# A recommendation tower on one core: tables first, swapped halves at the spread, five tiles of rows gathered by SyncE

## The chip, the cores and the metric

The program runs on one core of one Trainium2 chip. The metric is the device time of that core in microseconds (us), the median of several executions. Before the change it is 396.85 us.

## The reference

For each of 2048 samples, 26 rows of 128 numbers are looked up in 26 tables. With the dense row they make 27 vectors; the 351 products of pairs of them, and the dense row again, go through three layers.

```python
e = jnp.stack([tbl_0[ids[:, 0]], ..., tbl_25[ids[:, 25]]], axis=1)   # [2048, 26, 128]
combined = jnp.concatenate([e, r_dense_x[:, None, :]], axis=1)       # [2048, 27, 128]
interact = jnp.einsum('bfd,bgd->bfg', combined, combined)[:, TRIU_I, TRIU_J]
h = jnp.concatenate([interact, r_dense_x], axis=1)
h = jnp.maximum(h @ W_top1 + b_top1, 0.0)                            # 479 -> 512
h = jnp.maximum(h @ W_top2 + b_top2, 0.0)                            # 512 -> 256
y = h @ W_top3                                                       # 256 -> 1
```

## The kernel before, in words

The 2048 samples are 16 tiles of 128, taken in 8 superblocks `s` of two tiles `t`; (s, t) names a tile below. Each engine has its own program, and semaphores join them. The order on each engine is the order in which the code is written.

**Two ways to look up.** Eight of the tables of 1000 rows (`ONEHOT`) are kept in SBUF as a high and a low part (`table_hi`, `table_lo`). VectorE compares the row numbers (`ids_all`) with 0 to 7 (`build`, L879, eight compares for a table `k`) and TensorE multiplies the tables by the result (`lookup_part`, L445). The other 18 tables are gathered: GpSimd issues one indirect DMA for a table and a tile (`gather`, L395), 18 in a tile, tile after tile. TensorE turns what lands (`rows_fill`, L472) in six groups; the list `GROUPS` says which tables are in which. Group 4 is tables 21, 23 and 25; group 5 is table 4 alone, whose gather is the last of its tile. ScalarE drains the groups to `features`.

**Tiles by row.** Table 21 is left out of GpSimd's list for tile 1 of superblocks 3, 5 and 7 (`by_row`). SyncE gathers those 128 rows one by one into one of two places of `rows_by_row` (`load_rows`, L356 to L360): a batch is one load of 16 row numbers into registers (L356), then 16 DMAs of one row of 512 bytes (L360). `rows_fill` waits until all 128 rows of its tile have landed. In `load_rows` a tile that reuses a place waits for the tile that had it.

**SyncE's loop.** For each (s, t) from (1, 0) on: wait until group 5 of (s-1, t) is drained, load the dense rows of (s, t) (L313), then in `spread_ids` wait until VectorE has built half of superblock s's compares, and spread the row numbers of superblock s+1 for the half that is now free from DRAM to 125 partitions (L337), and then `load_rows`. The spread of half t for superblock s+1 waits for the build of table 3 (t = 0) or 7 (t = 1) of superblock s.

**TensorE's loop.** For each superblock: `rows_fill` for (s, 0), group 0 to 5, with the first layer of the superblock before; products of pairs for (s, 0) (`gram`, L501) with the lookups of tables 0 to 3 for superblock s+1 between them; `rows_fill` for (s, 1) with the second layer; products for (s, 1) with the lookups of tables 4 to 7. `build` runs at most two tables ahead of the lookups.

**Start.** SyncE loads all row numbers at once (`gather_ids`, L308, which releases GpSimd), then once more in six pieces in an order in which the tiles of superblocks 1, 4 and 7 are swapped (`ids_raw`, L310), then the eight tables (L321, L322). VectorE casts the numbers to fp16 (L1015), TensorE transposes them (L679), and ScalarE copies them to `ids_rows` and `row_ids` (L703). They are swapped since `features` has a ring of three slots, in which the second tile of those superblocks lies before the first (`first_tile`).

Of the kernel before, what the change touches and what calls it, by code (L numbers as in the profile page):

```python
# [19 lines left out]


def dlrm_tower(nc, dense, ids, tables, w1, b1, w2, b2, w3, out):
    fp32, f32r = mybir.dt.float32, mybir.dt.float32r
    fp16, i32 = mybir.dt.float16, mybir.dt.int32
    ALU = mybir.AluOpType
    ACT = mybir.ActivationFunctionType

    P = 128
# [26 lines left out]

    ROW_BATCH = 16
    BY_ROW, BY_ROW_BLOCKS = 21, [3, 5, 7]

    def by_row(s, t, f):
        return f == BY_ROW and t == 1 and s in BY_ROW_BLOCKS  # L60

# [67 lines left out]
    with ctx:  # L129
# [12 lines left out]
        rows_by_row = sb("rows_by_row", [P, 2, D], fp32)  # L142
        minus_row = sb("minus_row", [P, 1], fp32)
        ident = sb("ident", [P, P], fp32)
        ident16 = sb("ident16", [P, P], fp16)
# [8 lines left out]
        slots_flat = [features[:, i].rearrange("p c f -> p (c f)") for i in range(RING)]  # L154
        ids_raw = slots_flat[0][:, 0:TILES * NF].bitcast(i32).rearrange("p (t f) -> p t f", t=TILES)
        ids_half = slots_flat[0][:, TILES * NF:TILES * NF + SB // 2].bitcast(fp16).rearrange("p (t k) -> p t k", t=2)[:, :, 0:SUPER * NT]
        scratch = sb("scratch", [P, RING * SB + 2 * ZC * ZK], fp32)
# [49 lines left out]

        ids_loaded = sem("ids_loaded")
        gather_ids_loaded = sem("gather_ids_loaded")
# [59 lines left out]
        def ids_half_of(half):  # L269
            return ids_all[0:RP, half * NL // 2:(half + 1) * NL // 2].rearrange("p g j c -> p (g j) c")  # L270

        def last_tile(s, t):
            return s * 2 + t == TILES - 1
# [15 lines left out]

        ID_RUNS = []  # L290
        for phase in range(RING):
            for t in range(2):
                count = len(range(phase, SUPER, RING))
                at, tile = 2 * phase + t, 2 * phase + (t if first_tile(phase) == 0 else 1 - t)
                stop = 2 * RING * (count - 1) + 1
                ID_RUNS.append((slice(at, at + stop, 2 * RING), slice(tile, tile + stop, 2 * RING)))

        def run_of(fs):
# [6 lines left out]
        def _(sp):  # L305
            ids_v = ids.rearrange("(p t) f -> p t f", t=TILES)

            sp.dma_start(gather_ids[:, :, :], ids_v).then_inc(gather_ids_loaded, 16)  # L308
            for at, tiles in ID_RUNS:
                sp.dma_start(ids_raw[:, at, :], ids_v[:, tiles, :]).then_inc(ids_loaded, 16)  # L310

# [21 lines left out]
            def spread_ids(u, half):  # L333

                sp.wait_ge(onehot_built, (u - 1) * NO + (half + 1) * HALF)
                row = ids_dram[u * NT + half * HALF:u * NT + (half + 1) * HALF, :]
                sp.dma_start(ids_half_of(half), bass.AP(row.tensor, row.offset, [[0, RP], [SB, HALF], [1, SB]])).then_inc(ids_spread[half], 16)  # L337

# [8 lines left out]

            def load_rows(s, quarter):

                n = BY_ROW_BLOCKS.index(s)  # L350
                if n >= 2:
                    wait_drained(sp, BY_ROW_BLOCKS[n - 2], ROWT[1][ROW_GROUP])
                k = s * NT + NO
                place = 1 if first_tile(s % RING) == 0 else 0
                for c in range(quarter * P // 4, (quarter + 1) * P // 4, ROW_BATCH):
                    _, numbers = nc.values_load_multi_w_load_instructions(  # L356
                        row_ids[k:k + 1, place, c:c + ROW_BATCH], engines=[mybir.EngineType.SP],
                        min_val=0, max_val=tables[BY_ROW].shape[0] - 1, skip_runtime_bounds_check_because="row numbers lie within their table")
                    for j, number in enumerate(numbers):
                        sp.dma_start(rows_by_row[c + j:c + j + 1, n % 2, :],  # L360
                                     tables[BY_ROW][bass.ds(number, 1), :]).then_inc(rows_by_row_loaded[n % 2], 16)

            sp.wait_ge(row_ids_ready, 1)
            for s in range(1, SUPER):
                for t in range(2):

                    wait_drained(sp, s - 1, ROWT[t][-1])
                    load_dense(t, s * 2 + t)
                    if s < SUPER - 1:
                        spread_ids(s + 1, t)  # L370
                        load_rows(BY_ROW_BLOCKS[(s - 1) // 2], 2 * ((s - 1) % 2) + t)
            sp.wait_ge(y_ready, SUPER + 1)
# [38 lines left out]
        def _(pe):  # L411
# [43 lines left out]
            def rows_fill(s, t, g):  # L455
# [10 lines left out]
                for j, f in enumerate(GROUPS[g]):  # L466
                    src = rows[:, t, SLOTS.index(f), :]
                    if by_row(s, t, f):
                        n = BY_ROW_BLOCKS.index(s)
# [231 lines left out]
        def _(act):  # L701
# [84 lines left out]
            def superblock(s, phase):  # L786
# [32 lines left out]
                else:  # L819
# [7 lines left out]

            act.wait_ge(rows_numbered, 1)
            act.wait_ge(ids_transposed, 1)

            act.wait_ge(ids_rows_zeroed, 1)
            copy(ids_rows[0:SUPER * NT, :].rearrange("k (t q j) -> k t j q", j=4, q=QUADS),
                 idsp.rearrange("k (t j q) -> k t j q", j=4, q=QUADS)).then_inc(ids_ready, 1)
            copy(row_ids[:, :, :], idsp.rearrange("k (t c) -> k t c", t=2)).then_inc(row_ids_ready, 1)
            for k in range(NO):

                if k in AT:
                    drain_ids(0, AT.index(k))
                act.wait_ge(table_loaded[k], 32)
                copy(table_hi[:, k], table_raw[k]).then_inc(hi_ready, 1)  # L840
                if k in (3, 5):

                    drain_lookup(0, 0, k // 2 - 1)
# [13 lines left out]
        def _(dve):  # L857
            def build(s, k):
# [6 lines left out]
                if s == 0:  # L865
                    if j == 0:
                        wait_drained(dve, 0, ("ids", g))
                elif k % HALF == 0:
                    dve.wait_ge(ids_spread[k // HALF], s * 16)
# [139 lines left out]
            dve.memset(grams[:, :, :], 0.0).then_inc(grams_zeroed, 1)  # L1009
            zero_pads(1)  # L1010
            dve.memset(h1[:, :, :], 0.0).then_inc(w1z_zeroed, 1)
            dve.memset(h2[:, :, :], 0.0).then_inc(w1z_zeroed, 1)
            dve.wait_ge(ids_loaded, 16 * len(ID_RUNS))
            for k, f in enumerate(ONEHOT + [BY_ROW]):
                last = dve.tensor_copy(ids_half[:, :, k::NT], ids_raw[:, :, f].rearrange("p (s t) -> p t s", t=2))  # L1015
            last.then_inc(ids_cast, 1)

# [36 lines left out]
```

## Time and profile before

| | |
|---|---|
| device time, 3 runs | 396.52 to 397.24 us, median 396.85 us |
| the profiled execution | 396.85 us; span from its first to its last instruction 395.1 us, so 1.8 us lie around the span |
| TensorE | matmuls busy 361.6 us (92%), weight loads 345.1 us (87%) |
| GpSimd | 281.6 us (71%), 285 gathers of 985 ns on average |
| ScalarE, VectorE | 247.1 us (63%), 208.8 us (53%) |
| DMA | 77 GB/s on average over the span; 158 to 248 GB/s in the first 50 us |
| granted clock of TensorE | 1.000 of full speed |

Busy time counts only time in which an engine works. GpSimd's 71% has gaps of 0.3 us between one gather and the next that the profile puts down to "issue", which means that the engine waited for nobody. A row of the timeline gives the start, the duration, the engine, the line and the operation, and in brackets how long the engine sat idle before and what ended that. SPq is SyncE's queue of DMA issues. The time of a DMA row is that of its issue, not of its transfer.

### The profile page before, as it was taken

The page shows a single profiled execution, that of the slowest core. Times are in us where ns is not written, and L with a number is a line of the kernel's source. Part 1 is how long each engine was busy: PE and PEld are TensorE (multiplying, and loading weights), DVE is VectorE, ACT ScalarE, POOL GpSimd, SP SyncE. Part 2 cuts the span into 40 slices and gives each one's busy share as a digit, 9 for nine tenths or more (in the row PEclk, how much of TensorE's full clock was granted, in tenths as well). Part 3 has the DMA queues.
Part 4 walks back from the last instruction along what each step waited for, and adds up shares of the span by engine and source line. Part 5 has one row for each costly group of instructions (what it writes and reads, how often), then busy time and mean ns, then how long its engine had stood idle before and what let it go on. Part 6 is the DMA issues. An engine that isn't in the chain of part 4 may idle for free. (4 is left out here: it accounts for less than half of the span.)

```text
span 395.1 us, 9211 instructions
## 1 busy us (share of the span) xinstructions
PE 361.6 (92%) x2910; PEld 345.1 (87%) x2910; DVE 208.8 (53%) x791; ACT 247.1 (63%) x712; POOL 281.6 (71%) x292
## 2 busy tenths in 40 slices
PE   0788798999999999979999999989999999989887
PEld 0667798989998999979998999979999999979785
DVE  5896766444565447453474447463564447540344
ACT  2564666755766576656768467556767557667552
POOL 5877777777777777777777777777777777777400
PEclk9999999999999999999999999999999999999999
DMA  6985522212222221322222221312323222111100
GB/s 158 248 216 146 152 79 56 81 57 72 70 61 78 61 81 49 87 56 62 80 60 79 63 81 53 85 54 62 80 59 79 59 58 60 49 54 56 40 2 1
DMA packets 19849, 30.45 MB, mean 77 GB/s; under 512 B 8612, under 2 KB 12012, under 8 KB 19801
## 3 DMA queue, kind: packets, MB, share of 16 engines
q0 software_dynamic: 9120, 18.70, 17.9%
q1 hardware_dynamic: 10681, 11.17, 10.5%
q8 instruction: 23, 0.38, 0.4%
q14 instruction: 25, 0.20, 0.2%
HBM read 29.80 MB, written 0.05 MB: 76 GB/s over the span
## 5 line engine op out<-in xcount | busy, mean ns | idle before, releaser
L395 POOL DMA_INDIRECT rows<-in_tbl,gather_ids x285 | 280.8, 985 | 89.2 <-issue 86.6
L703 ACT ACTIVATE gram_sb<-gramp 27x104 f32<-27x104 f32 x488 | 121.6, 249 | 72.1 <-PE gramp L501 67.0
L879 DVE TENSOR_SCALAR onehot<-ids_all 125x256 fp32r<-125x256 f16 x512 | 128.0, 311 | 61.0 <-PE lookp L445 57.7
L501 PE MATMUL gramp<-features 128*123 128x104 f32 x992 | 122.7, 269 | 2.5 <-ACT features L703 2.3
L501 PEld LDWEIGHTS gramp<-features 128*123 128x123 f32 x992 | 116.3, 187 | 4.4 <-issue 4.2
L445 PE MATMUL lookp<-onehot,table_hi 125*128 125x256 f32 x512 | 79.3, 297 | 6.1 <-DVE onehot L879 6.0
L445 PE MATMUL lookp<-onehot,table_lo 125*128 125x256 f32 x512 | 75.7, 291 | 0.0
L445 PEld LDWEIGHTS lookp<-onehot,table_hi 125*128 125x128 f32 x512 | 66.8, 193 | 8.4 <-DVE onehot L879 8.4
L445 PEld LDWEIGHTS lookp<-onehot,table_lo 125*128 125x128 f32 x512 | 66.2, 193 | 0.0
L703 ACT ACTIVATE features<-fillp 128x512 f32<-128x512 f32 (+1 forms) x64 | 48.7, 761 | 2.9 <-PE fillp L472 2.1
L890 DVE STREAM_TRANSPOSE gram_sb<-gram_sb 128x832 f32<-128x832 f32 (+2 forms) x18 | 17.1, 948 | 48.5 <-issue 44.6
L472 PE MATMUL fillp<-ident,rows 128*128 128x128 f32 x192 | 31.9, 275 | 6.6 <-DMA rows<-in_tbl,gather_ids 4.2
L703 ACT ACTIVATE features<-lookp 128x512 f32<-128x512 f32 x32 | 26.1, 863 | 16.1 <-PE lookp L445 15.7
L472 PEld LDWEIGHTS fillp<-ident,rows 128*128 128x128 f32 x192 | 23.4, 141 | 11.0 <-ACT scratch L703 4.5
L703 ACT ACTIVATE features<-gramp 128x512 f32<-128x512 f32 (+3 forms) x36 | 25.2, 700 | 8.8 <-PE gramp L472 4.7
L535 PE MATMUL mlpp<-w_sb,h 128*128 128x256 f32 x112 | 28.9, 380 | 0.0
L769 ACT ACTIVATE h<-mlpp,b_sb 128x256 f32<-128x256 f32 x28 | 11.8, 471 | 26.7 <-PE mlpp L524 26.7
L524 PE MATMUL mlpp<-zT_hi,w1z_hi 126*128 126x256 f32 x84 | 24.8, 295 | 0.0
L524 PE MATMUL mlpp<-zT_hi,w1z_lo 126*128 126x256 f32 x84 | 23.5, 279 | 0.0
L524 PE MATMUL mlpp<-zT_lo,w1z_hi 126*128 126x256 f32 x84 | 23.4, 279 | 0.0
L535 PEld LDWEIGHTS mlpp<-w_sb,h 128*128 128x128 f32 x112 | 19.1, 191 | 1.4
L472 PE MATMUL gramp<-ident,rows 128*128 128x128 f32 x109 | 17.3, 275 | 2.7 <-DMA rows<-in_tbl,gather_ids 2.7
(81 smaller groups left out, 234.6 us busy)
## 6 DMA issues: line engine op xcount, KB each, us to landing
rows_by_row<-in_tbl SPq DMA_DIRECT2D x384, 0.5 KB
rows<-in_tbl,gather_ids POOLq DMA_INDIRECT x285, 2.5
ids_all<-ids_dram SPq DMA_DIRECT2D x14, 250.0 KB
features<-in_tbl SPq DMA_DIRECT2D x4, 448.0 KB
rows<-in_r_dense_x SPq DMA_DIRECT2D x16, 64.0 KB
rows<-in_tbl SPq DMA_DIRECT2D x2, 448.0 KB
w_sb<-in_W_top SPq DMA_DIRECT2D x1, 512.0 KB
scratch<-in_tbl SPq DMA_DIRECT2D x1, 448.0 KB
```

The lines of the kernel that those rows point to most:

```text
L395: pool.indirect_dma_start(rows[:, t, SLOTS.index(f), :], None, tables[f], bass.IndirectOffsetOnAxis(ap=gather_ids[:, s * 2 + t, f:f + 1], ...
L445: last = pe.matmul(lookp[g % 2][:, j * SB:(j + 1) * SB], table[:, k, c, :], onehot[:, k % HOTS, c, :], start=(half == 0 and c == 0), stop= ...
L472: last = pe.transpose(fillp[bank][:, j * D:(j + 1) * D], src, ident[:, :])
L501: last = pe.matmul(bank[0:GW, q * 4 * GC:(q + 1) * 4 * GC], quad.rearrange("d j f -> d (j f)")[:, 0:GW], quad[:, :, 0:GC], start=True, sto ...
L524: last = pe.matmul(units(n), w[:, c, n * P:(n + 1) * P], zT[:, c, :], start=False, stop=(c == ZC - 1 and w is w1z_lo), skip_group_check=True)
L535: last = pe.matmul(mlpp[:, 0, t * N2:(t + 1) * N2], h1[:, c, t * P:(t + 1) * P], w2_sb[:, c, :], start=(c == 0), stop=(c == N1 // P - 1))
L703: return act.activation(o, i, ACT.Copy)
L769: last = act.activation(h1[:, n, :], mlpp[:, half, n % 2 * SB:(n % 2 + 1) * SB], ACT.Relu, bias=b1_sb[:, n:n + 1])
L879: last = dve.tensor_scalar(onehot[:, k % HOTS, c, :], ids_all[0:RP, g, j, :], float(c), None, ALU.is_equal)
L890: return dve.transpose(gramsT[:, :, :].rearrange("p g f -> p (g f)")[:, flat], grams[:, :, :].rearrange("p g q -> p (g q)")[:, flat])
```

## The change

1. The second load of the row numbers (`ids_raw`, `ID_RUNS`, six DMAs) is gone. VectorE casts from `gather_ids`, the copy that GpSimd uses. The tables are thus the first thing that SyncE issues behind it. The casts stand ahead of the memsets of `h1`, `h2` and one slot's pads.
2. Since nothing is swapped any longer in `ids_rows`, the spread of superblocks 1, 4 and 7 is made in two DMAs for a half, each for one tile, with the tiles exchanged at the destination.
3. ScalarE begins with a copy of one column (`first_copy`), ahead of its wait for the transposed numbers. The first table's high part stands ahead of the first `drain_ids`. `row_ids` is written later, in the pass for table 1, and scaled by 512, so that it holds byte offsets.
4. SyncE's row DMAs take the byte offset as it is: table 21 is seen as bytes.
5. Five tiles instead of three are gathered by row: (2,0), (3,0), (4,1), (5,1), (7,0). Three batches of 16 rows stand in each pass of SyncE's loop instead of two, counted through all tiles: batch b belongs to tile b // 8 of that list, and pass n (from 0, (1,0)) issues batches 3n to 3n+2.

```diff
-    ROW_BATCH = 16
-    BY_ROW, BY_ROW_BLOCKS = 21, [3, 5, 7]
+    ROW_BATCH, ROW_BYTES = 16, 4 * D
+    BY_ROW, BY_ROW_TILES = 21, [(2, 0), (3, 0), (4, 1), (5, 1), (7, 0)]
+    BATCHES = 3
 
     def by_row(s, t, f):
-        return f == BY_ROW and t == 1 and s in BY_ROW_BLOCKS
+        return f == BY_ROW and (s, t) in BY_ROW_TILES
...
             sp.dma_start(gather_ids[:, :, :], ids_v).then_inc(gather_ids_loaded, 16)
-            for at, tiles in ID_RUNS:
-                sp.dma_start(ids_raw[:, at, :], ids_v[:, tiles, :]).then_inc(ids_loaded, 16)
...
                 row = ids_dram[u * NT + half * HALF:u * NT + (half + 1) * HALF, :]
-                sp.dma_start(ids_half_of(half), bass.AP(row.tensor, row.offset, [[0, RP], [SB, HALF], [1, SB]])).then_inc(ids_spread[half], 16)
+                if first_tile(u % RING) == 0:
+                    sp.dma_start(ids_half_of(half), bass.AP(row.tensor, row.offset, [[0, RP], [SB, HALF], [1, SB]])).then_inc(ids_spread[half], 16)
+                else:
+                    for t in range(2):
+                        sp.dma_start(ids_half_of(half)[:, :, (1 - t) * P:(2 - t) * P],
+                                     bass.AP(row.tensor, row.offset + t * P, [[0, RP], [SB, HALF], [1, P]])).then_inc(ids_spread[half], 16)
...
+            def load_rows(batch):
+
+                n, c = batch // (P // ROW_BATCH), batch % (P // ROW_BATCH) * ROW_BATCH
+                s, t = BY_ROW_TILES[n]
                 if n >= 2:
-                    wait_drained(sp, BY_ROW_BLOCKS[n - 2], ROWT[1][ROW_GROUP])
+                    before, at = BY_ROW_TILES[n - 2]
+                    wait_drained(sp, before, ROWT[at][ROW_GROUP])
                 k = s * NT + NO
...
+                for j, place in enumerate(places):
+                    sp.dma_start(rows_by_row[c + j:c + j + 1, n % 2, :].bitcast(u8),
+                                 by_row_bytes[bass.ds(place, ROW_BYTES)].unsqueeze(0)).then_inc(rows_by_row_loaded[n % 2], 16)
...
                     if s < SUPER - 1:
                         spread_ids(s + 1, t)
-                        load_rows(BY_ROW_BLOCKS[(s - 1) // 2], 2 * ((s - 1) % 2) + t)
+                    for batch in itertools.islice(batches, BATCHES):
+                        load_rows(batch)
...
             act.wait_ge(rows_numbered, 1)
+            copy(first_copy[:, :], minus_row[:, :])
             act.wait_ge(ids_transposed, 1)
...
-            copy(row_ids[:, :, :], idsp.rearrange("k (t c) -> k t c", t=2)).then_inc(row_ids_ready, 1)
             for k in range(NO):
 
+                act.wait_ge(table_loaded[k], 32)
+                copy(table_hi[:, k], table_raw[k]).then_inc(hi_ready, 1)
                 if k in AT:
                     drain_ids(0, AT.index(k))
-                act.wait_ge(table_loaded[k], 32)
-                copy(table_hi[:, k], table_raw[k]).then_inc(hi_ready, 1)
+                if k == 1:
+                    act.activation(row_ids[:, :, :], idsp.rearrange("k (t c) -> k t c", t=2), ACT.Copy,
+                                   scale=float(ROW_BYTES)).then_inc(row_ids_ready, 1)
...
-            dve.wait_ge(ids_loaded, 16 * len(ID_RUNS))
-            for k, f in enumerate(ONEHOT + [BY_ROW]):
-                last = dve.tensor_copy(ids_half[:, :, k::NT], ids_raw[:, :, f].rearrange("p (s t) -> p t s", t=2))
-            last.then_inc(ids_cast, 1)
```

SyncE, start of the program, before. `features<-in_ids` are the six pieces of `ids_raw`; the first two tables go to `rows`. Line numbers of the changed kernel, below, are its own.

```order
L308 DMA gather_ids<-in_ids 128x416
L310 DMA features<-in_ids 128x3x26 x4
L310 DMA features<-in_ids 128x2x26 x2
L321 DMA rows<-in_tbl 112x1024
L322 DMA rows<-in_tbl 13x1024
```

The same place in the changed kernel:

```order
L304 DMA gather_ids<-in_ids 128x416
L315 DMA rows<-in_tbl 112x1024
L316 DMA rows<-in_tbl 13x1024
L307 DMA rows<-in_r_dense_x 128x128
L315 DMA rows<-in_tbl 112x1024
```

The six pieces are gone, and the tables moved up by six rows.

SyncE, the beginning of its first batch, before: for each row a register operation (ISA) and a DMA of 128 floats.

```order
L356 TENSOR_LOAD row_ids
L360 ISA
L360 DMA rows_by_row<-in_tbl 1x128
L360 ISA
L360 DMA rows_by_row<-in_tbl 1x128
```

SyncE in the changed kernel, passes (5,1) and (6,0). The dense rows mark the start of a pass; the two `ids_all` DMAs are the spread for superblock 7. The first three batches are 27, 28 and 29, the next 30, 31 and 32, of which 31 is the last of tile (5,1).

```order
L307 DMA rows<-in_r_dense_x 128x128
L332 DMA ids_all<-ids_dram 125x1024
L355 TENSOR_LOAD row_ids
L360 DMA rows_by_row<-in_tbl 1x512 x16
L355 TENSOR_LOAD row_ids
L360 DMA rows_by_row<-in_tbl 1x512 x16
L355 TENSOR_LOAD row_ids
L360 DMA rows_by_row<-in_tbl 1x512 x16
L307 DMA rows<-in_r_dense_x 128x128
L335 DMA ids_all<-ids_dram 125x4x128 x2
L355 TENSOR_LOAD row_ids
L360 DMA rows_by_row<-in_tbl 1x512 x16
```

The register operation is gone, and the last rows of a tile now stand behind the next superblock's spread.

## Rows read from the trace of the kernel before

**Rows 1.** Waits of all engines: engine, line, releaser: us in total, times, longest

```profile
POOL rows L395 <- issue: 86.6, 284, 0.3
...
PE fillp L472 <- DMA rows<-in_tbl,gather_ids: 4.2, 6, 0.8
...
PE gramp L472 <- DMA rows<-in_tbl,gather_ids: 2.7, 4, 1.2
```

**Rows 2.** GpSimd's gathers, line 395: ns least, median, most; first, last start; landing

```profile
L395 POOL DMA_INDIRECT rows<-in_tbl,gather_ids x285: 940/947/1641, 4.2 to 370.7; - x143
...
DMA to landing us min/median/max: 2.4/2.5/4.4
```

**Rows 3.** Timeline of TensorE, transposes of groups 4 (gramp) and 5 (fillp)

```profile
80.07 0.33 PE L472 MATMUL fillp<-ident,rows 128*128 128x128 f32 x1 [0.26 <-ACT scratch L703]
...
124.56 0.52 PE L472 MATMUL gramp<-ident,rows 128*128 128x128 f32 x3 [0.19 <-DMA rows<-in_tbl,gather_ids]
125.84 0.30 PE L472 MATMUL fillp<-ident,rows 128*128 128x128 f32 x1 [0.77 <-DMA rows<-in_tbl,gather_ids]
...
170.44 0.52 PE L472 MATMUL gramp<-ident,rows 128*128 128x128 f32 x3 [1.20 <-DMA rows<-in_tbl,gather_ids]
171.78 0.30 PE L472 MATMUL fillp<-ident,rows 128*128 128x128 f32 x1 [0.83 <-DMA rows<-in_tbl,gather_ids]
...
215.89 0.30 PE L472 MATMUL fillp<-ident,rows 128*128 128x128 f32 x1 [0.56 <-DMA rows<-in_tbl,gather_ids]
...
261.65 0.30 PE L472 MATMUL fillp<-ident,rows 128*128 128x128 f32 x1 [0.76 <-DMA rows<-in_tbl,gather_ids]
...
285.64 0.27 PE L472 MATMUL gramp<-ident,rows_by_row 128*128 128x128 f32 x1
...
351.87 0.30 PE L472 MATMUL fillp<-ident,rows 128*128 128x128 f32 x1 [0.78 <-DMA rows<-in_tbl,gather_ids]
```

**Rows 4.** Timeline of GpSimd: the last gathers of tiles (1,0) and (7,0)

```profile
77.40 0.95 POOL L395 DMA_INDIRECT rows<-in_tbl,gather_ids  x1 [0.31 <-issue]
...
349.23 0.94 POOL L395 DMA_INDIRECT rows<-in_tbl,gather_ids  x1 [0.30 <-issue]
```

**Rows 5.** Timeline of SyncE's queue: spreads in passes (3,0), (3,1), (6,0), (6,1)

```profile
141.37 0.26 SPq L337 DMA_DIRECT2D ids_all<-ids_dram  x1
...
161.97 0.26 SPq L337 DMA_DIRECT2D ids_all<-ids_dram  x1
...
277.34 0.26 SPq L337 DMA_DIRECT2D ids_all<-ids_dram  x1
279.05 14.62 SPq L360 DMA_DIRECT2D rows_by_row<-in_tbl  x32
...
298.44 0.26 SPq L337 DMA_DIRECT2D ids_all<-ids_dram  x1
```

**Rows 6.** SyncE's batches, lines 356 and 360: durations in ns, least, median, most

```profile
L356 SPq TENSOR_LOAD <-row_ids x24: 1213/1240/1282, 53.5 to 306.7; - x24
...
L360 SPq FUSED_REGOPS  x384: 37/37/47, 54.8 to 314.5; - x192
L360 SPq MOVE rows_by_row<-in_tbl x384: 29/29/38, 54.9 to 314.5; - x192
L360 SPq DMA_DIRECT2D rows_by_row<-in_tbl x384: 224/228/304, 54.9 to 314.6; - x192
```

**Rows 7.** DMA issues: engine, operation, count, KB each, us from issue to landing

```profile
out_y<-y SPq DMA_DIRECT2D x1, 8.0 KB, 1.4
```

**Rows 8.** Timeline of the start, SyncE's queue, ScalarE and VectorE

```profile
1.19 3.06 SPq L310 DMA_DIRECT2D features<-in_ids  x6
...
7.26 1.28 ACT L703 ACT_TABLE_LOAD   x1 [7.26 <-PE mlpp L679]
...
8.56 0.73 ACT L703 ACTIVATE ids_rows<-mlpp 72x256 f16<-72x256 f16 x1
...
11.66 1.22 DVE L1020 TENSOR_TENSOR table_lo<-rows,table_hi 125x1024 fp32r<-125x1024 f32 x1 [3.67 <-ACT table_hi L703]
```

More of the change, by code:

```diff
@@ L19 @@
 from contextlib import ExitStack
+import itertools
 def dlrm_tower(nc, dense, ids, tables, w1, b1, w2, b2, w3, out):
     fp32, f32r = mybir.dt.float32, mybir.dt.float32r
-    fp16, i32 = mybir.dt.float16, mybir.dt.int32
+    fp16, i32, u8 = mybir.dt.float16, mybir.dt.int32, mybir.dt.uint8
     ALU = mybir.AluOpType
@@ L143, in dlrm_tower @@
         minus_row = sb("minus_row", [P, 1], fp32)
+        first_copy = sb("first_copy", [P, 1], fp32)
         ident = sb("ident", [P, P], fp32)
@@ L154, in dlrm_tower @@
         slots_flat = [features[:, i].rearrange("p c f -> p (c f)") for i in range(RING)]
-        ids_raw = slots_flat[0][:, 0:TILES * NF].bitcast(i32).rearrange("p (t f) -> p t f", t=TILES)
-        ids_half = slots_flat[0][:, TILES * NF:TILES * NF + SB // 2].bitcast(fp16).rearrange("p (t k) -> p t k", t=2)[:, :, 0:SUPER * NT]
+        ids_half = slots_flat[0][:, 0:SB // 2].bitcast(fp16).rearrange("p (t k) -> p t k", t=2)[:, :, 0:SUPER * NT]
         scratch = sb("scratch", [P, RING * SB + 2 * ZC * ZK], fp32)
@@ L206, in dlrm_tower @@
         last_zp = [gramp[1][0:ZK, 0:P], gramp[0][0:ZK, 0:P], gramp[1][0:ZK, P:2 * P]]
-        ids_loaded = sem("ids_loaded")
         gather_ids_loaded = sem("gather_ids_loaded")
@@ L270, in ids_half_of, with spreads_until @@
             return ids_all[0:RP, half * NL // 2:(half + 1) * NL // 2].rearrange("p g j c -> p (g j) c")
+        def spreads_until(s):
+            return sum(1 + first_tile(u % RING) for u in range(1, s + 1))
         def last_tile(s, t):
@@ L288, in wait_drained @@
             eng.wait_ge(bank_drained[bank], count)
[L290 to L296, printed above, removed]
         def run_of(fs):
@@ L346, in _ @@
             spread_ids(1, 1)
-            def load_rows(s, quarter):
-                n = BY_ROW_BLOCKS.index(s)
+            def load_rows(batch):
+                n, c = batch // (P // ROW_BATCH), batch % (P // ROW_BATCH) * ROW_BATCH
+                s, t = BY_ROW_TILES[n]
                 if n >= 2:
-                    wait_drained(sp, BY_ROW_BLOCKS[n - 2], ROWT[1][ROW_GROUP])
+                    before, at = BY_ROW_TILES[n - 2]
+                    wait_drained(sp, before, ROWT[at][ROW_GROUP])
                 k = s * NT + NO
[L354 to L361, printed above, removed]
+                _, places = nc.values_load_multi_w_load_instructions(
+                    row_ids[k:k + 1, t, c:c + ROW_BATCH], engines=[mybir.EngineType.SP],
+                    min_val=0, max_val=(tables[BY_ROW].shape[0] - 1) * ROW_BYTES,
+                    skip_runtime_bounds_check_because="row numbers lie within their table")
+                for j, place in enumerate(places):
+                    sp.dma_start(rows_by_row[c + j:c + j + 1, n % 2, :].bitcast(u8),
+                                 by_row_bytes[bass.ds(place, ROW_BYTES)].unsqueeze(0)).then_inc(rows_by_row_loaded[n % 2], 16)
+            batches = iter(range(len(BY_ROW_TILES) * (P // ROW_BATCH)))
+            by_row_bytes = tables[BY_ROW].rearrange("v d -> (v d)").bitcast(u8)
             sp.wait_ge(row_ids_ready, 1)
@@ L370, in _ @@
                         spread_ids(s + 1, t)
-                        load_rows(BY_ROW_BLOCKS[(s - 1) // 2], 2 * ((s - 1) % 2) + t)
+                    for batch in itertools.islice(batches, BATCHES):
+                        load_rows(batch)
+            assert next(batches, None) is None
             sp.wait_ge(y_ready, SUPER + 1)
@@ L468, in rows_fill @@
                     if by_row(s, t, f):
-                        n = BY_ROW_BLOCKS.index(s)
+                        n = BY_ROW_TILES.index((s, t))
                         pe.wait_ge(rows_by_row_loaded[n % 2], (n // 2 + 1) * 16 * P)
@@ L868, in build @@
                 elif k % HALF == 0:
-                    dve.wait_ge(ids_spread[k // HALF], s * 16)
+                    dve.wait_ge(ids_spread[k // HALF], spreads_until(s) * 16)
                     numbers = ids_half_of(k // HALF).rearrange("p k c -> p (k c)")
@@ L1009, in _ @@
             dve.memset(grams[:, :, :], 0.0).then_inc(grams_zeroed, 1)
-            zero_pads(1)
+            dve.wait_ge(gather_ids_loaded, 16)
+            for k, f in enumerate(ONEHOT + [BY_ROW]):
+                last = dve.tensor_copy(ids_half[:, :, k::NT], gather_ids[:, :, f].rearrange("p (s t) -> p t s", t=2))
+            last.then_inc(ids_cast, 1)
             dve.memset(h1[:, :, :], 0.0).then_inc(w1z_zeroed, 1)
             dve.memset(h2[:, :, :], 0.0).then_inc(w1z_zeroed, 1)
-            dve.wait_ge(ids_loaded, 16 * len(ID_RUNS))
-            for k, f in enumerate(ONEHOT + [BY_ROW]):
-                last = dve.tensor_copy(ids_half[:, :, k::NT], ids_raw[:, :, f].rearrange("p (s t) -> p t s", t=2))
-            last.then_inc(ids_cast, 1)
+            zero_pads(1)
             def split(k):
```

## The prediction

> **What bounds the kernel now.** I read the list of waits first. GpSimd waits for nobody between its gathers: 284 gaps of 0.3 us, all "issue", 86.6 us in all [rows 1]. A gather takes 0.947 us in the median [rows 2], so one leaves every 1.25 us, and the last of the 285 starts at 370.7 us. TensorE waits 6.9 us in all for gathered rows, in ten places of 1.2 us at most [rows 1]. The timeline shows where: at groups 4 and 5 of the tiles (s, 0), from (2,0) on [rows 3]. So two chains run side by side at nearly the same pace. GpSimd's sets when TensorE may do group 5 of (s, 0); TensorE's own work sets the rest. The last gather of (1,0) starts at 77.40 us and lands 2.5 us later [rows 2, 4], at 79.9 us; TensorE turns it at 80.07 us. From there on TensorE has no lead over GpSimd.
>
> What does a wait cost? From group 5 to group 5 of the next superblock TensorE takes 45.77, 45.94 and 44.11 us [rows 3]. Without the waits at each end (0.96, 2.03 and 0.56 us, where those of groups 4 and 5 are added) 44.8, 43.9 and 43.55 us are left. The first stretch has no wait ahead of it, the second one of 0.96 us, the third one of 2.03 us. So a stretch behind a wait is shorter: about 0.9 us of 0.96 us and 1.25 us of 2.03 us are paid back, since the other engines catch up meanwhile. I take 1.3 us as the most that any wait is paid back. That makes the 6.9 us worth much less than they look, and long waits nearly full price.
>
> **The start.** Six DMA issues of 3.06 us in all are gone ahead of the tables [rows 8], so the tables leave 3.1 us earlier. ScalarE's first copy waited for TensorE's transposes, then for a table load of 1.28 us; that load now runs while it waits. The casts also begin earlier. VectorE's first subtraction, at 11.66 us [rows 8], may come 3 to 4.4 us earlier, and the lookups with it. But GpSimd is released by the same first DMA as before and has the same 54 gathers for (0,0) to (1,0). At (1,0) the cover ends: only the 0.2 us between 79.9 and 80.07 us can be won. Value: 0.1 us; bounds 0 and, if TensorE's earlier arrival lets the stretch behind it be shorter, 1.3 us, which GpSimd takes back at (2,0). The rest of the edits there (memsets behind the casts, `row_ids` in a later pass) lie under this slack of 3 us too; without it they would cost their own microsecond or so.
>
> On the table load the page "ScalarE: Activation LUTs" of the Trainium skill, section "What ACT_TABLE_LOAD costs", says that a switch costs a load of about 1.28 us and then a drain of about 1.38 us, 2.66 us together. The trace has the 1.28 us, but the next copy begins at 8.56 us, 1.30 us behind the load's start [rows 8], so no drain is seen here. By the page the edit would be worth 1.4 us more at the start, and nothing more at the end, as GpSimd binds at (1,0).
>
> **Fewer gathers.** Up to group 5 of (7,0) GpSimd now leaves out five gathers instead of two, so it is there 3 x 1.25 = 3.75 us earlier; at (2,0) and (4,0) it is 1.25 us earlier, at (3,0) and (5,0) 2.5 us. Over all 283 gathers remain, 2.5 us less.
>
> **SyncE's passes.** What takes the place of the gathers has to be there in time. Before, a pass has two batches: from the end of the spread, 277.60 us, to the last row's issue, 293.67 us [rows 5], are 16.1 us, 8.05 us each: 1.24 us of load and 16 rows at some 0.42 us. A row is a register operation of 37 ns, a MOVE of 29 ns and a DMA issue of 228 ns [rows 6], and three gaps of about 0.04 us. The change takes away the register operation with its gap, 0.077 us, or 1.2 us a batch: 6.8 us. Bounds: if the MOVE went too, 5.6 us; if the byte form saved nothing, 8.05 us. I take 6.8 us, because the MOVE carries the DMA's names in the trace and the register operation carries none [rows 6].
>
> Three batches are 20.4 us, with 0.4 us for the dense rows. A spread in two pieces costs two issues instead of one of 0.26 us; by the six issues of small pieces, 3.06 us for six [rows 8], one costs at most 0.51 us; I take 0.85 us for the pair, bounds 0.55 and 1.05 us. From the last issue to the landing I take 1.4 us, the one landing of a small DMA on this queue [rows 7]; upper bound 2.5 us, that of a gather [rows 2]. Which batch stands in which pass decides the rest.
>
> Tile (5,1) is tile 3 of the list, batches 24 to 31. Batches 30 and 31 stand in pass (6,0), behind the spread for superblock 7, and that waits until VectorE has built table 3 of superblock 6: before, at 277.34 us [rows 5]. TensorE wants these rows for group 4 of (5,1) at 285.64 us [rows 3], 8.3 us later. Both times hang on TensorE's own progress, so they move together. Now the rows are there 0.85 + 13.6 + 1.4 = 15.85 us after the spread's release. **TensorE waits 7.5 us.** Before, the rows for this tile had been issued a superblock earlier, and there is no wait at 285.64 us.
>
> Tile (3,0) is tile 1, batches 8 to 15, and 15 stands in pass (3,1). Pass (3,0) begins its spread at 141.37 us [rows 5] and is through at 141.37 + 0.85 + 20.4 + 0.4 = 163.0 us, 1 us behind the release of the next spread at 161.97 us. Batch 15 has landed at 163.0 + 0.85 + 6.8 + 1.4 = 172.1 us. TensorE wants it at 170.44 - 1.20 = 169.2 us [rows 3]: **2.8 us of waiting** instead of 2.03 us for gathers.
>
> Tile (2,0) ends in pass (2,0) with time to spare, and (4,1) too. For (7,0), from the spread at 298.44 us [rows 5] on stand seven batches: 0.85 + 7 x 6.8 + 0.8 + 1.4 = 50.65 us, so 349.1 us, against group 4 at about 351.87 - 1.3 - 0.7 = 349.9 us. That just holds.
>
> On the load of numbers the page "DMA: Bandwidth & Descriptors", section "Latency and other measured facts", of the Trainium skill gives a floor of about 0.6 us for a load into registers. The trace has 1.24 us in the median and 1.21 us at least, for 16 numbers [rows 6]. By the page's figure both waits would be smaller, by 1.3 us at (5,1); by the row they are as above, and the row decides.
>
> **The sum**, along group 5, in times of the profiled execution. (1,0): 80.0 us. (2,0): GpSimd, 125.84 - 1.25 = 124.6 us; TensorE alone would be there by 123.5 us. (3,0): 124.6 + 43.9 + 2.8 = 171.3 us; GpSimd 169.3 us. (4,0): + 43.5 = 214.8 us; GpSimd 214.6 us. (5,0): no wait ahead, + 44.8 = 259.6 us; GpSimd 259.2 us. Group 4 of (5,1): 24.0 us before [rows 3], now up to 1 us more because no wait lies ahead, so + 24.5 + 7.5 = 291.6 us. From there to (7,0) it was 66.2 us, with about 2 us of waits; both go, and 1.3 us are paid back, where before some 0.4 us were: + 63.4 = 355.0 us. Behind (7,0) there were 396.85 - 351.87 = 45.0 us to the end of the execution, with 1.0 us paid back; now 46.0 us. Together **401.0 us**, 4.15 us (1.0%) more than 396.85 us. The profiled execution equals the median of the runs, so nothing is added.
>
> **Rivals.** (A) The rows by SyncE are never late. Then GpSimd sets (7,0), 3.75 us earlier, and the time is 396.85 - 3.75 = 393.1 us. It needs batches 30 and 31 in 8.3 - 0.85 - 1.4 = 6.05 us, that is about 0.11 us a row behind two loads, or a release that comes 7.5 us earlier against TensorE. A DMA issue alone is 0.228 us. For it speaks only that the register operation hid more than its length. (B) The byte form saves nothing. With 8.05 us a batch (5,1) waits 10.05 us, (3,0) 7.9 us, and (7,0), where seven batches then take 59.4 us, another 7.9 us: 401.0 + 2.55 + 5.1 + 7.9 = 416.5 us. (C) The MOVE goes too, 5.6 us a batch. Then (3,0) waits 0.6 us and is bound by GpSimd, as are (4,0) and (5,0) at 259.2 us; (5,1) waits 5.15 us and stands at 288.3 us, (7,0) at 351.7 us: 397.7 us. (D) The landings are late and the pieces dear, both at their upper bound: 1.3 to 1.5 us more at each tile and 0.6 us at (7,0): 404.4 us.
>
> **How the numbers follow.** The forecast with C and D, whose ends it takes in, has 0.80, A 0.10, B 0.05; 0.05 is left for a mixture in which a faster queue and shorter waits cancel, 396.1 to 397.6 us. The range from 397.0 to 404.5 us holds the first case. Two tenths of a percent, 0.8 us, is about what a measurement of this kernel can tell from no change. Faster by more: 0.10. Within: 0.05. Slower by more: 0.85, which is 0.80 and B's 0.05.
>
> **What would show it.** A wait of TensorE's L472 for `rows_by_row` of 7 to 8 us in group 4 of (5,1), and one of about 3 us in (3,0); no register operation in SyncE's rows and one row each 0.34 us; ScalarE's table load in the first two microseconds and VectorE's first subtraction at 7 to 8.7 us; a wait of TensorE for gathers at (0,0) or (1,0) of some 3 us in all that was not there, and group 5 of (1,0) again at 80 us; 283 gathers, the last near 368 us, and none that TensorE waits for behind (5,1). The prediction is wrong if the wait at (5,1) is below 4 us, if GpSimd's gathers as a whole take another pace at the start, or if the waits are paid back by more than 1.3 us each.

## The result, and the profile after

The changed kernel takes 408.93 us (408.52 to 409.44, 4 executions) against 396.71 us of the kernel before, measured beside it: a ratio of 1.031, interval 1.029 to 1.033. It is slower by 12.2 us. I had forecast slower by 4.2 us, in a range that ended at 404.5 us, so the direction was right and the size was not. The profiled execution took 409.33 us, with a span of 407.2 us.

The page of the changed kernel: busy time, the span in 40 slices, and GpSimd's gathers.

```profile
PE 365.8 (90%) x2910; PEld 348.8 (86%) x2910; DVE 209.5 (51%) x791; ACT 247.5 (61%) x713; POOL 278.2 (68%) x290
...
PE   3874998999999999799999999999489999999896
...
PEclk9996999999999999989999999999979999999999
...
L399 POOL DMA_INDIRECT rows<-in_tbl,gather_ids x283 | 277.4, 980 | 88.8 <-issue 85.4
```

The same two rows of the kernel before:

```profile
PE   0788798999999999979999999989999999989887
...
PEclk9999999999999999999999999999999999999999
```

These rows answer the question where to look. A slice is about 10 us long. In the slice from 285 us TensorE's row now has a 4, between a 9 and an 8, and the row of its granted clock, which was 9 in every slice before, now has a 6, an 8 and a 7. The waits (engine, line, releaser: us in total, times, longest) name the first:

```profile
PE gramp L476 <- DMA rows_by_row<-in_tbl: 11.1, 2, 7.7
```

The 6.9 us of waits for gathered rows [rows 1] are gone behind the first tile, and 11.1 us for the rows that SyncE gathers have come, in two places. The timeline of TensorE at both, groups 3 to 5 of (3,0) and of (5,1):

```profile
169.80 0.49 PE L476 MATMUL fillp<-ident,rows 128*128 128x128 f32 x3
173.70 0.30 PE L476 MATMUL gramp<-ident,rows_by_row 128*128 128x128 f32 x1 [3.41 <-DMA rows_by_row<-in_tbl]
173.84 0.47 PE L476 MATMUL gramp<-ident,rows 128*128 128x128 f32 x2
174.10 0.42 PE L476 MATMUL fillp<-ident,rows 128*128 128x128 f32 x1
...
296.87 0.45 PE L476 MATMUL gramp<-ident,rows_by_row 128*128 128x128 f32 x1 [7.68 <-DMA rows_by_row<-in_tbl]
```

Before, the same places are at 170.44, 171.78 and 285.64 us [rows 3]. What SyncE did meanwhile, its queue in passes (3,0), (3,1) and (6,0):

```profile
142.77 0.99 SPq L335 DMA_DIRECT2D ids_all<-ids_dram  x2
...
164.25 1.00 SPq L335 DMA_DIRECT2D ids_all<-ids_dram  x2
...
280.94 1.00 SPq L335 DMA_DIRECT2D ids_all<-ids_dram  x2
283.33 18.74 SPq L360 DMA_DIRECT2D rows_by_row<-in_tbl  x48
```

The rows of (5,1) are there 296.87 - 280.94 = 15.9 us behind the spread, and TensorE wanted them 7.68 us earlier, 8.25 us behind it. The prediction had 15.85 and 8.3 us. For (3,0), batch 15 is there 9.45 us behind the spread at 164.25 us, where I had 9.05 us.

The second loss is in the clock. Windows of the changed kernel (stretch, length, busy time and instructions of TensorE, its weight loads, VectorE, ScalarE and GpSimd, then granted clock, DMA share and GB/s):

```profile
34.00:42.00 8.00, 5.01 (x28) 4.96 (x28) 0.51 (x1) 1.21 (x2) 6.16 (x7) 0.57 0.75 180
...
174.00:178.00 4.00, 4.00 (x20) 3.64 (x18) 2.10 (x9) 1.07 (x2) 3.08 (x4) 0.57 0.22 57
...
285.00:297.00 12.00, 4.32 (x28) 3.60 (x27) 3.64 (x19) 3.72 (x7) 9.24 (x10) 0.85 0.24 62
297.00:304.00 7.00, 7.00 (x46) 6.53 (x47) 3.00 (x10) 3.61 (x12) 5.17 (x7) 0.76 0.24 60
```

Of the two levels, 1.2 and 2.4 GHz, the lower one lasts for some 7 us from 34 us on, some 3.4 us from 174 us on and some 7 us from 293.5 us on, half of the last while TensorE still waits. (A granted clock of 0.57 over 8 us means that the lower level held for 0.43 / 0.5 of them, 6.9 us; the others are worked out in the same way.) Each stands right behind, or in, a wait of 3.4 us or more. The transpose of group 5 at 174.10 us takes 0.42 us; before, it took 0.30 us [rows 3].

The first of the three belongs to the start. There ScalarE, VectorE and GpSimd show:

```profile
0.75 1.28 ACT L707 ACT_TABLE_LOAD   x1 [0.75 <-PEq L1050]
2.04 0.20 ACT L707 ACTIVATE first_copy<-minus_row 128x1 f32<-128x1 f32 x1
4.83 0.73 ACT L707 ACTIVATE ids_rows<-mlpp 72x256 f16<-72x256 f16 x1 [2.58 <-PE mlpp L683]
```
```profile
7.10 1.16 DVE L1027 TENSOR_TENSOR table_lo<-rows,table_hi 125x1024 fp32r<-125x1024 f32 x1
```
```profile
29.40 1.56 POOL L399 DMA_INDIRECT rows<-in_tbl,gather_ids  x1 [0.31 <-issue]
```
```profile
33.56 0.52 PE L476 MATMUL gramp<-ident,rows 128*128 128x128 f32 x3 [3.44 <-DMA rows<-in_tbl,gather_ids]
37.07 0.45 PE L476 MATMUL fillp<-ident,rows 128*128 128x128 f32 x1 [2.99 <-DMA rows<-in_tbl,gather_ids]
...
81.25 0.33 PE L476 MATMUL fillp<-ident,rows 128*128 128x128 f32 x1 [0.26 <-ACT scratch L707]
```

The first subtraction is 4.6 us earlier than before [rows 8]. But the last gather of (0,0) leaves at 29.4 us, about as before (29.6 us), and its rows are there only at 37 us. TensorE waits 6.4 us in all, has group 5 of (0,0) later than before (37.07 against 35.68 us), and group 5 of (1,0) at 81.25 us, 1.2 us later than before [rows 3].

### The profile page after: what moved, and what is told of

It is laid out like the page before. It is cut to its first block and busy times, and to the rows that moved or that the text cites. A ratio compares the mean times of both kernels' runs of the same rounds, so it can differ in the third digit from the quotient of the medians.

```text
span 407.2 us, 9356 instructions
## 1 busy us (share of the span) xinstructions
PE 365.8 (90%) x2910; PEld 348.8 (86%) x2910; DVE 209.5 (51%) x791; ACT 247.5 (61%) x713; POOL 278.2 (68%) x290
## 5 line engine op out<-in xcount | busy, mean ns | idle before, releaser
L399 POOL DMA_INDIRECT rows<-in_tbl,gather_ids x283 | 277.4, 980 | 88.8 <-issue 85.4
L897 DVE STREAM_TRANSPOSE gram_sb<-gram_sb 128x832 f32<-128x832 f32 (+2 forms) x18 | 17.1, 948 | 47.4 <-issue 43.5
L539 PE MATMUL mlpp<-w_sb,h 128*128 128x256 f32 x112 | 29.8, 390 | 0.0
```

Of the source, the lines that this page charges most:

```text
L399: pool.indirect_dma_start(rows[:, t, SLOTS.index(f), :], None, tables[f], bass.IndirectOffsetOnAxis(ap=gather_ids[:, s * 2 + t, f:f + 1], ...
L539: last = pe.matmul(mlpp[:, 0, t * N2:(t + 1) * N2], h1[:, c, t * P:(t + 1) * P], w2_sb[:, c, :], start=(c == 0), stop=(c == N1 // P - 1))
L897: return dve.transpose(gramsT[:, :, :].rearrange("p g f -> p (g f)")[:, flat], grams[:, :, :].rearrange("p g q -> p (g q)")[:, flat])
```

## The experiments

Times are medians of several executions, each set beside executions of the kernel before; the clock of the small end of a program, behind the last matmul, is left aside. Starts and windows are those of the one execution of each kernel that was profiled. "Group 5 of (1,0)" and the like are starts of the transposes, as in rows 3.

**Another list of tiles.** The theory: rows that come late, and the clock behind them. The rival: the start, the pieces and the byte form.

```diff
-    BY_ROW, BY_ROW_TILES = 21, [(2, 0), (3, 0), (4, 1), (5, 1), (7, 0)]
+    BY_ROW, BY_ROW_TILES = 21, [(2, 0), (3, 1), (4, 1), (6, 0), (7, 1)]
```

> The changed kernel with another list of five tiles: (2,0), (3,1), (4,1), (6,0), (7,1), each of which has its last batch in its own pass of SyncE's loop. Theory L (the time is lost by rows that come too late at (3,0) and (5,1), 3.4 and 7.7 us, and by TensorE's clock at half speed for 3.4 and 6.8 us behind them): no wait for rows_by_row, granted clock 1.0 from 41 us on, group 5 of (1,0) at 81.2 us, then about 44.75 us a superblock, 395 to 397 us in all. Rival S (the start, the pieces and the byte form cost it): over 402 us.

Measured: 396.97 us, ratio to before 0.9994 (0.9977 to 1.0011). There is no wait for `rows_by_row`, and behind 42 us the clock stays at 1.0. Four waits for gathers are left, 8.1 us in all, and 7.7 us of these are two waits at (0,0):

```profile
PE gramp L476 <- DMA rows<-in_tbl,gather_ids: 6.3, 2, 6.1
...
PE fillp L476 <- DMA rows<-in_tbl,gather_ids: 1.8, 2, 1.6
```

So which pass holds a tile's last batch is worth 12.0 us, the whole loss, and the rival falls. What remains is no gain either: five tiles instead of three, and all of the new start, come out level with the kernel before.

**The three tiles of before.**

```diff
-    BY_ROW, BY_ROW_TILES = 21, [(2, 0), (3, 0), (4, 1), (5, 1), (7, 0)]
-    BATCHES = 3
+    BY_ROW, BY_ROW_TILES = 21, [(3, 1), (5, 1), (7, 1)]
+    BATCHES = 2
```

> The changed kernel with the three tiles of before, (3,1), (5,1), (7,1), two batches a pass; the start, the pieces and the byte form stay as changed. Theory L: no late rows, clock 1.0 behind the start, 396 to 398 us, with small waits for GpSimd's gathers as before, since three more gathers stand ahead of (7,0). Rival S: over 402 us, since all that it blames is still there.

Measured: 397.18 us, ratio 1.0010 (0.9992 to 1.0027), no wait for `rows_by_row`. As the theory has it. Waits for gathers behind the start, which I had expected with only two tiles left out ahead of (7,0), did not come. TensorE is 2.4 us later at (1,0) than before (82.5 us), which leaves GpSimd a lead.

**Three batches ahead of the spread.** The same five tiles as in the change, another order in the pass.

```diff
-                    if s < SUPER - 1:
-                        spread_ids(s + 1, t)
                     for batch in itertools.islice(batches, BATCHES):
                         load_rows(batch)
+                    if s < SUPER - 1:
+                        spread_ids(s + 1, t)
```

> The changed kernel with its own five tiles, but in each pass of SyncE's loop the three batches stand ahead of the spread and its wait. Theory L: batches 30 and 31 no longer wait for VectorE's table 3, the rows of (5,1) land some 4 us ahead of group 4, those of (3,0) too; no wait for rows_by_row, no fall of the clock behind 42 us, 396 to 398 us. If the batches are late for SyncE's own pace and not for the order, the waits stay above 3 us: over 402 us.

Measured: 397.05 us, ratio 1.0005 (0.9990 to 1.0020), and no wait for `rows_by_row`. So the wait in the spread, with the batches queued behind it, made the rows late, and not SyncE's pace alone. For (3,0) that wait is the one of pass (3,0): in the changed kernel SyncE has issued the dense rows there at 138.9 us and the spread goes at 142.77 us, while in pass (3,1) the spread, at 164.25 us, follows the dense rows at once.

**The clock.** TensorE is given work in the two waits, to tell whether its standing still makes the clock fall.

```diff
+                        for _ in range({(3, 0): 28, (5, 1): 66}.get((s, t), 0)):
+                            pe.transpose(fillp[bank][:, 0:D], ident[:, :], ident[:, :])
                         pe.wait_ge(rows_by_row_loaded[n % 2], (n // 2 + 1) * 16 * P)
```

> The changed kernel, with 28 transposes of the identity ahead of TensorE's wait for rows at (3,0) and 66 at (5,1), into the bank that group 4 fills next; at about 0.11 us each they fill 3.1 and 7.3 us of the waits of 3.4 and 7.7 us. The output is unchanged. If the clock falls because TensorE stood still (theory C), it stays at 1.0 at both places and 1.7 + 3.4 = 5.1 us come back: about 404 us. If the fall has another cause, or costs nothing on the path, it stays at 408.9 us.

Measured: 405.76 us (404.19 to 406.44), ratio 1.020 (1.016 to 1.024) against 1.031 of the change. The windows at the same places, and the transposes of (3,0), (4,0), (5,1) and (7,0):

```profile
168.00:174.00 6.00, 6.00 (x53) 5.85 (x53) 3.48 (x16) 3.92 (x7) 4.53 (x5) 1.00 0.27 73
174.00:178.00 4.00, 4.00 (x34) 3.90 (x33) 2.88 (x13) 1.57 (x4) 3.02 (x4) 1.00 0.21 55
285.00:297.00 12.00, 11.83 (x94) 10.87 (x92) 2.37 (x9) 3.42 (x7) 9.05 (x10) 1.00 0.20 55
297.00:304.00 7.00, 7.00 (x63) 6.97 (x63) 5.77 (x22) 4.48 (x17) 5.38 (x6) 1.00 0.21 60
```
```profile
174.27 0.27 PE L478 MATMUL fillp<-ident,rows 128*128 128x128 f32 x1
...
218.06 0.33 PE L478 MATMUL fillp<-ident,rows 128*128 128x128 f32 x1 [0.26 <-ACT scratch L709]
...
295.20 0.33 PE L478 MATMUL gramp<-ident,rows_by_row 128*128 128x128 f32 x1 [0.17 <-DMA rows_by_row<-in_tbl]
...
360.14 0.33 PE L478 MATMUL fillp<-ident,rows 128*128 128x128 f32 x1 [0.26 <-ACT scratch L709]
```

The rows come nearly as late as in the changed kernel (0.3 to 0.4 us earlier, counted from the group 5 ahead of them), and the clock holds. The theory that the wait brings the clock down stands. By the medians it costs 3.2 us, not the 5.1 us I expected, since half of the slow time at (5,1) lies inside the wait itself. From (3,0) to (4,0) the changed kernel takes 45.4 us and this one 43.8 us; from group 4 of (5,1) to group 5 of (7,0) it is 66.2 against 64.9 us. TensorE's work paces these stretches, so half clock for some 3 us each is 1.6 and 1.2 us of path, 2.8 us together.

The page "TensorE: Matmul & The Clock Gate" of the Trainium skill, section "What's actually happening", says that a gate passes part of the 2.4 GHz clock according to how busy the engine has been, and that an idle TensorE runs at 1.2 GHz. The trace agrees: 0.57 granted over 174 to 178 us behind a wait of 3.41 us, 1.00 in the same stretch where the wait was filled.

**One spread in one piece.**

```diff
-                if first_tile(u % RING) == 0:
+                if True:
                     sp.dma_start(ids_half_of(half), ...)
...
-            return sum(1 + first_tile(u % RING) for u in range(1, s + 1))
+            return s
```

> The changed kernel with every spread in one DMA, as if nothing were swapped; the compares of superblocks 1, 4 and 7 then take the two tiles' numbers in the wrong order, so the output is not the reference's. If the pieces cost SyncE what their issues show (1.0 us a pair against 0.26 us), the rows of (3,0) come 1.5 us earlier and those of (5,1) 0.75 us, and the first spread sooner: 405.5 to 407 us. If the pieces cost only at the start, about 407.7 us. If they cost nothing: 408.9 us.

Measured: 405.90 us, ratio 1.023 (1.019 to 1.027), 3.0 us less than the change and within the first range expected. The waits for rows fall from 11.1 to 8.3 us, (3,0) from 3.4 to about 1.5 us. There the clock no longer falls: in this kernel it is low from 34 and from 290 us on only, and the stretch from (3,0) to (4,0) is 1.6 us shorter than in the change (43.8 us). Group 5 of (1,0) is at 81.24 us, as in the change. In pass (3,0) the first row leaves 1.62 us behind the spread's start, 2.35 us in the change. So a pair of pieces holds up the rows queued behind it by 0.7 us, and costs nothing at the start; here the pieces also decided whether the clock fell at (3,0).

**Row numbers instead of bytes**, with the list of `in_time`.

```diff
-                   scale=float(ROW_BYTES)).then_inc(row_ids_ready, 1)
+                   scale=1.0).then_inc(row_ids_ready, 1)
...
-                    sp.dma_start(rows_by_row[c + j:c + j + 1, n % 2, :].bitcast(u8),
-                                 by_row_bytes[bass.ds(place, ROW_BYTES)].unsqueeze(0)).then_inc(...)
+                    sp.dma_start(rows_by_row[c + j:c + j + 1, n % 2, :],
+                                 tables[BY_ROW][bass.ds(place, 1), :]).then_inc(...)
```

> The kernel of in_time without the byte form: the registers hold row numbers, and each row DMA has its register operation again. If a batch then takes 8.05 us as before the change, a pass has 24.6 us against TensorE's 22.4 us, SyncE falls behind by 2 us a pass, and the rows of (4,1) come about 10 us late: over 408 us, and 283 gathers do not help. If the register operation was hidden beside the DMA issue, 397 us.

Measured: 415.08 us, ratio 1.047 (1.045 to 1.049), 18.1 us more than `in_time`. SyncE's passes follow one another without a gap, one in 25.1 us in these rows:

```profile
205.61 0.32 SPq L332 DMA_DIRECT2D ids_all<-ids_dram  x1
207.46 22.82 SPq L360 DMA_DIRECT2D rows_by_row<-in_tbl  x48
230.32 0.37 SPq L307 DMA_DIRECT2D rows<-in_r_dense_x  x1
230.74 0.32 SPq L332 DMA_DIRECT2D ids_all<-ids_dram  x1
```

With the register operation 48 rows and two of three loads take 22.8 us, in the change 18.7 us: 4.1 us, or 0.085 us a row, a little more than the 0.077 us worked out from rows 6. The rows of (4,1) come 15.5 us late. With these five tiles, three batches a pass, the byte form is what keeps SyncE in time.

**The start: weights left out.** Why do the gathers of (0,0) land so late?

```diff
-            for c, at, row, n in W1Z_RUNS:
+            for c, at, row, n in W1Z_RUNS[:1]:
                 sp.dma_start(w1z_raw[c][at:at + n, :], w1[row:row + n, :]).then_inc(w1z_loaded, 16)
...
-                act.wait_ge(w1z_loaded, 16 * len(W1Z_RUNS))
+                act.wait_ge(w1z_loaded, 16)
```

> The kernel of in_time without 27 of the 28 loads of the first layer's weights at the start; those rows stay zero, so the output is not the reference's. Theory W (the gathers of (0,0) land 5 to 7.5 us behind their issue because these loads fill the DMA queues): they land about 2.5 us behind it, TensorE has group 5 of (0,0) at 33 to 34 us instead of 37.7, waits less than 3 us there, the clock does not fall, and group 5 of (1,0) comes at 78 to 79.5 us instead of 81.9: 394 to 395.5 us in all. Rival X (the spread for superblock 1, issued at 30 us, delays them): no difference, 397 us.

Measured: 395.24 us, ratio 0.9958 (0.9940 to 0.9976). TensorE has group 5 of (0,0) at 33.5 us and of (1,0) at 78.7 us, 4.2 and 3.2 us earlier than in `in_time`. The landings still take 4 us, and the clock still falls for 3.4 us, so the weights are the larger cause of the late landings and not the only one. The run does not part them fully from the first spread, which leaves at 24 us here and at 28.4 us in `in_time`; the next experiment gives the size of that part. Of the 3.2 us, 2.7 us are left at group 5 of (7,0) in the profiled execution (348.44 against 351.12 us), which was the fastest of its five; the medians of all differ by 1.7 us. TensorE waits for gathers again, once at (0,0) and ten times behind the start:

```profile
PE gramp L476 <- DMA rows<-in_tbl,gather_ids: 5.0, 4, 3.0
...
PE fillp L476 <- DMA rows<-in_tbl,gather_ids: 4.2, 7, 1.2
```

**The start: the first spread later.**

```diff
+            wait_drained(sp, 0, ROWT[0][-1])
             spread_ids(1, 0)
```

> The kernel of in_time, where SyncE waits until group 5 of (0,0) is drained before it issues the first spread. Rival X: the gathers of (0,0) land 2.5 us behind their issue, at 33.8 us, where now 37.3; VectorE gets the numbers of superblock 1 no earlier than now. Theory W: the gathers land as late as now, or a little earlier, and the spread comes 4 to 7 us later, so that TensorE waits for compares at 43 us and the whole takes 1 to 4 us more: 398 to 401 us.

Measured: 396.64 us, ratio 0.9990 (0.9974 to 1.0006). Group 5 of (0,0) comes at 36.5 us, 1.2 us earlier than in `in_time`. Neither theory had it: the spread is a small part of the crowding, and its lateness (VectorE waits 11.1 us for it, 7.0 us in `in_time`) does not cost the 1 to 4 us that theory W gave.

**The start: the waits filled.** Transposes as above, at groups 4 and 5 of (0,0), 55 and 6 on `in_time`, 50 and 2 on `spread_later`.

> The kernel of in_time with 55 transposes of the identity ahead of TensorE's wait for gathers in group 4 of (0,0), and 6 in group 5: about 6.7 us of work in waits of 6.1 and 1.6 us. Theory C: the clock stays at 1.0 there too. TensorE is busy for about 4.5 us of the 10.2 us at half clock in in_time, so about 2 us come back at group 5 of (1,0), 80 us, and 1.5 to 2.2 us at the end: 394.8 to 395.5 us. If the half clock there costs nothing on the path: 397 us.

Measured: 395.83 us, ratio to before 0.9976 (0.9965 to 0.9987). The windows of `in_time` and of this kernel:

```profile
31.00:42.00 11.00, 4.99 (x25) 5.02 (x25) 1.46 (x6) 1.53 (x3) 8.29 (x9) 0.53 0.69 168
```
```profile
31.00:42.00 11.00, 10.89 (x97) 10.68 (x95) 1.56 (x7) 1.73 (x5) 8.26 (x10) 1.00 0.72 173
```

Group 5 of (0,0) is at the same time in both (37.68 and 37.78 us), that of (1,0) 1.7 us earlier with the clock held (80.25 against 81.94 us). At the end 1.1 us are left of that by the medians, and 0.7 us by the two ratios to the kernel before, whose intervals overlap; both are less than the 1.5 us I had as the least. Again waits for gathers have come, 6.5 us in all, of which 1.6 us stand at (0,0), and group 5 of (7,0) is where it was (351.10 against 351.12 us).

> The kernel of spread_later with 50 and 2 such transposes at the same two places. Both causes of the late start are then smaller: the gathers of (0,0) land 1.4 us earlier and the clock holds. 394 to 395.5 us, the least of all that compute everything; if the later spread then makes TensorE wait for compares instead, 396.5 us.

Measured: 397.60 us, ratio 1.0026 (1.0011 to 1.0042): a miss, and above even the slower case. TensorE now waits 5.5 us for compares (3.9 us in `filler_start`), because the numbers for superblock 1 come later; group 5 of (0,1) is at 61.6 us against 60.6 us. The gains of the two edits do not add. The twelve executions fall into two groups, six of 396.6 to 397.3 us with a mean granted clock of 1.0 and six of 397.9 to 398.9 us with 0.995 or 0.996. Only one of the first group has a trace, so where the clock falls in the others is not shown; but the first group alone is above `filler_start` too.

**The old start, the new tiles.** The kernel before, with three batches a pass, byte offsets and the list of `in_time`.

```diff
-    ROW_BATCH = 16
-    BY_ROW, BY_ROW_BLOCKS = 21, [3, 5, 7]
+    ROW_BATCH, ROW_BYTES = 16, 4 * D
+    BY_ROW, BY_ROW_TILES = 21, [(2, 0), (3, 1), (4, 1), (6, 0), (7, 1)]
+    BATCHES = 3
```

> The kernel before, with the five tiles of in_time, three batches a pass and byte offsets; its start (second load of the numbers, tables behind it, one spread in one DMA, late table load of ScalarE) is that of before. If the new start brings nothing at the end (theory N), group 5 of (1,0) is at 80.1 us against 81.9 in in_time, then 44.75 us a superblock: 394.5 to 396 us, the fastest so far. If the new start is worth something that the wait at (0,0) hides, this one is slower than in_time: over 397 us.

Measured: 395.85 us, ratio 0.9967 (0.9951 to 0.9983), a time as expected. Group 5 of (1,0) is at 81.1 us, where I had 80.1 us, and no wait for gathers is among TensorE's waits at all. It has the largest gain of the kernels that compute everything, with `filler_start` beside it; their intervals overlap. Against `in_time` it is 1.1 us, with intervals that just overlap, and 0.9 us at (1,0).

## Why the prediction was right and wrong

**The two chains.** That GpSimd's gathers and TensorE's work run side by side, and that fewer gathers take the waits away, held: behind (0,0) TensorE never waits for a gather in the changed kernel. So did the worth of it, much less than 6.9 us. In `old_start`, without any such wait, a superblock takes (350.04 - 81.08) / 6 = 44.83 us, before (351.87 - 80.07) / 6 = 45.30 us, so the waits had cost 2.8 us in all.

**The late rows.** That batches 30 and 31 stand behind the spread of pass (6,0), and 15 behind that of (3,1), was the right mechanism, shown by three runs that move the tile or the batch and lose the wait. 7.5 us were forecast at (5,1) and came as 7.7 us. 2.8 us at (3,0) came as 3.4 us: the rows are there 9.45 us behind the spread and not 9.05 us, in part since a pair of pieces takes 1.0 us and not 0.85 us to issue, and TensorE wants them 0.2 us sooner behind it.

**Where the 8 us are missing.** Against the chain of the sum, up to the profiled execution (409.33 us):

| stretch | forecast | measured | difference |
|---|---|---|---|
| start to (1,0) | 80.0 | 81.25 | +1.25 |
| to (2,0) | 44.6 | 44.75 | +0.15 |
| to (3,0) | 46.7 | 48.1 | +1.4 |
| to (4,0) | 43.5 | 45.4 | +1.9 |
| to (5,0) | 44.8 | 44.7 | -0.1 |
| to group 4 of (5,1) | 32.0 | 32.6 | +0.6 |
| to (7,0) | 63.4 | 66.2 | +2.8 |
| to the end | 46.0 | 46.3 | +0.3 |

**The step that failed is that a wait costs its length less what is paid back, up to 1.3 us.** For waits of 1 to 2 us the rows of before bore it out. I carried it over to waits of 3.4 and 7.7 us, where something comes in that no wait behind the start of before was long enough to show: TensorE's clock falls to half. By `filler` that is 2.8 us of the missing time in the two stretches, 3.2 us by the medians. It hides in the same stretches, to (4,0) and to (7,0), in which the prediction counted 1.3 us as paid back each time. With the clock held, 1.0 us does come back behind (3,0) (43.8 us against 44.8 us), and nothing behind (5,1): 64.9 us in `filler`, 65.0 us in `in_time`, which has no wait there. Why nothing comes back behind the longer wait, no run shows. The stretch to (3,0) failed by the same term: I had GpSimd set (2,0), so that TensorE would wait there and the next stretch be short, 43.9 us. TensorE is at (2,0) at 126.0 us and waits for no gather, and without its wait that stretch takes 48.1 - 3.4 = 44.7 us. The clock (2.8 us), what was not paid back (2.6 us), the start (1.25 us) and the longer waits (0.8 us) make 7.5 of the 8.3 us; the rest is spread over the stretches.

**The start.** That GpSimd binds at (1,0), so that at most 0.2 us can be won, was right in that no more was won, and blind to a loss. I took the landing of 2.5 us, the median of 285 gathers, for the last gather of (0,0); its worst case of 4.4 us was in the same row [rows 2]. TensorE turns its rows 7.7 us behind its start (29.40 to 37.07 us). In the 40 us in which the tables and weights are loaded, TensorE waits 6.4 us instead of the 3 us foretold, its clock falls, and it comes 1.25 us late to (1,0). GpSimd itself, which I had bind there, was 1.7 us early (the last gather of (1,0) starts at 75.7 us against 77.4 us [rows 4]), so it bound nothing.

**The rivals.** A (never late) gives 393.1 us; the runs that make it true by moving tiles stand at 396.97 and, with the old start, at 395.85 us. TensorE's own 44.8 us a superblock, not GpSimd, is then the bound. B (the byte form saves nothing) is told apart by rows of 0.34 us, (18.7 - 2 x 1.24) / 48. It would have cost 15.5 us by my sum; `row_numbers`, on the better list, costs 18.1 us. C falls, as the MOVE of 29 ns is still in each row. D had the size of the pieces nearly right (1.0 us of its 1.05 us), and its 404.4 us is still 4.5 us short, as it has no term for the clock either.

## What to carry to other kernels

Before work is put behind a wait on an in-order queue, ask for each piece when the wait ends and when the piece is wanted: here the last 32 of the 128 rows of (5,1) stood behind a wait that ended 8.25 us ahead of their use, and the last 16 of (3,0) behind a spread that went 6 us ahead of theirs. In this kernel, which TensorE bounds, the waits of 3.4 and 7.7 us had a second price, half clock behind them, and one of 1.5 us had not: look at the granted clock behind every long wait. And take the landing time of a transfer from the stretch in question, not from the median of the run.

## What the runs showed that I had not expected

- A wait of 3.41 us was followed by 3.4 us at half clock, and one of 7.7 us by as much within the wait as behind it. A wait of about 1.5 us at (3,0) (`one_piece`) left the clock where it was. Ahead of the first matmul, at 6.8 us in the kernel before, the granted clock is 1.0 all the same, so these rows give no length of idle time at which it falls.
- Work without a use, put in a wait, made the whole faster: by 3.2 us at (3,0) and (5,1), by 0.7 to 1.1 us at (0,0), where the intervals overlap.
- A gather's rows were used 7.7 us behind its start, from 29 to 37 us, where the landing is 2.6 us in the median. The DMA engines were busy for less than half of the time on average meanwhile (shares of 0.25, 0.54, 0.38 and 0.59 in the four stretches of 2 us from 29 us on). That some of the engines have a backlog that the mean hides would fit, but no run shows it.
